# Sliding-window attention on one tile of 128 keys per head, the own half's probabilities masked on VectorE

## What was changed

In a step with two key tiles, columns of the two tiles exclude each other: row `r` may use column `c` of its own tile if `c <= r` and of the tile before if `c > r`. The changed kernel therefore keeps one tile `sc` of 128 columns per head.

- ACT `own_scores` copies the own tile's scores from PSUM to `sc` (a new instruction, 128x512), and DVE overwrites the columns above the row with the scores of the tile before, by a predicated copy (128x512, the mask is the right half of `window`). It replaces the addition of `window` over 128x1024. A first-tile step keeps its addition over 128x512.
- Maximum, exponential and normalising work on 128 columns per head in every step.
- `turn` has 4 transposes in every step and takes the two banks by turns, so it waits for `low_probs(s-2)` in place of `low_probs(s-1)`. `move` is one copy.
- `weigh` multiplies all turned probabilities with the values of the tile before, and the own tile's part of them (`ph[:, 1]`, `pl[:, 1]`) with the difference of the two tiles' values. The number of matmuls is the same, 6. The own part is made by DVE in `low_probs`: a subtraction from PSUM as before, and two multiplications with the 0/1 table `causal`, 128x512 each, with both inputs in SBUF.
- The differences of neighbouring tiles' values are made once per unit: DVE in `low_values` one more subtraction (128x384, with PSUM as a source), POOL `split_steps` three instructions of 128x384, in the iteration after.
- Semaphores of small DVE steps are merged; `largest` of a two-tile step waits for ACT's copy.

```diff
             def turn(s):
                 pe.wait_ge(norm_s, s + 1)
-                if s:
-                    pe.wait_ge(p_low, s)
-                for kt in range(first_tile(s), 2):
-                    for h in range(QG):
-                        last = pe.transpose(turn_bank[kt][:, h * P:(h + 1) * P],
-                                            sc[:, s % 2, h, kt * P:(kt + 1) * P], k.ident[:, :])
+                if s >= 2:
+                    pe.wait_ge(p_low, s - 1)
+                for h in range(QG):
+                    last = pe.transpose(turn_bank[s % 2][:, h * P:(h + 1) * P], sc[:, s % 2, h, :], k.ident[:, :])
                 last.then_inc(p_turned, 1)
...
+                v = t - 1 if two_tiles(s) else t
+                last = product(pe, pvb, (vh[:, v, :], vl[:, v, :]), (flat(ph[:, 0, :, :]), flat(pl[:, 0, :, :])),
+                               True, not two_tiles(s))
+                if two_tiles(s):
+                    pe.wait_ge(step_low, s // BT_ + 1)
+                    b, i = t // BT_, t % BT_ - 1
+                    last = product(pe, pvb, (vsh[:, b, i, :], vsl[:, b, i, :]),
+                                   (flat(ph[:, 1, :, :]), flat(pl[:, 1, :, :])), False, True)
...
             def low_values(u):
...
                 dve.tensor_tensor(vl[:, b * BT_:(b + 1) * BT_, :], bank_of(u, VV).rearrange("p (t d) -> p t d", d=HD),
-                                  plain(vh[:, b * BT_:(b + 1) * BT_, :]), ALU.subtract).then_inc(v_low, 1)
+                                  plain(vh[:, b * BT_:(b + 1) * BT_, :]), ALU.subtract)
+                if u:
+                    dve.wait_ge(step_low, u)
+                dve.tensor_tensor(flat(vs[:, :, :]), bank_of(u, VV)[:, HD:], plain(flat(vh[:, b * BT_:(b + 1) * BT_ - 1, :])),
+                                  ALU.subtract).then_inc(v_low, 1)
             def low_probs(s):
                 dve.wait_ge(p_moved, s + 1)
-                for kt in range(first_tile(s), 2):
-                    last = dve.tensor_tensor(flat(pl[:, kt, :, :]), turn_bank[kt], plain(flat(ph[:, kt, :, :])), ALU.subtract)
-                last.then_inc(p_low, 1)
+                if two_tiles(s):
+                    dve.tensor_tensor(pl[:, 0, :, :], turn_bank[s % 2].rearrange("p (h q) -> p h q", q=P), plain(ph[:, 0, :, :]),
+                                      ALU.subtract).then_inc(p_cut, 1)
+                    dve.tensor_tensor(ph[:, 1, :, :], plain(ph[:, 0, :, :]), allowed, ALU.mult)
+                    dve.wait_ge(p_cut, two_tile_steps(s))
+                    dve.tensor_tensor(pl[:, 1, :, :], plain(pl[:, 0, :, :]), allowed, ALU.mult).then_inc(p_low, 1)
...
             def largest(s):
...
+                if two_tiles(s):
+                    dve.wait_ge(sc_copied, two_tile_steps(s))
+                    dve.copy_predicated(sc[:, s2, :, :], beyond.bitcast(I32), score_bank[:, :, 0:P]).then_inc(masked, 1)
...
+            def own_scores(s):
+                if s >= STEPS or not two_tiles(s):
+                    return
+                act.wait_ge(sc_mm, s + 1)
+                if s >= 2:
+                    act.wait_ge(p_turned, s - 1)
+                act.activation(sc[:, s % 2, :, :], score_bank[:, :, P:2 * P], ACT.Copy).then_inc(sc_copied, 1)
...
                 if 0 <= s - 2:
                     high(s - 2)
+                own_scores(s + 1)
```

More of the change, by code:

```diff
@@ L1621, in ahead_items, with two_tiles, two_tile_steps, rows_of @@
         return (s + 1) // BT_ + 1, ((0,), (1, 2), (3, 4), (VT, VV))[(s + 1) % BT_]
+    def two_tiles(s):
+        return s % BT_ != 0
+    def two_tile_steps(s):
+        return s - s // BT_
+    def rows_of(s, n):
+        return 3 * s + n
+    allowed = k.causal[:, :].unsqueeze(1).broadcast_to([P, QG, P])
     def emit(block, acc_done):
@@ L1799, in _ @@
                 u, items = ahead_items(s)
-                for h in items:
+                rope_add(u, items[0])
+                for h in items[1:]:
                     rope_add(u, h)
+                if t % BT_ == BT_ - 1:
+                    split_steps((s + 1) // BT_)
                 if s >= 0 and t < 4:
@@ L1981, in weigh @@
                     pe.wait_ge(o_low, s)
-                for kt in range(first_tile(s), 2):
-                    last = product(pe, pvb, (vh[:, t - 1 + kt, :], vl[:, t - 1 + kt, :]),
-                                   (flat(ph[:, kt, :, :]), flat(pl[:, kt, :, :])), kt == first_tile(s), kt == 1)
+                v = t - 1 if two_tiles(s) else t
[6 more added lines that the diff above has]
+                                   (flat(ph[:, 1, :, :]), flat(pl[:, 1, :, :])), False, True)
                 last.then_inc(pv_mm, 1)
@@ L2070, in low_probs @@
             def low_probs(s):
                 dve.wait_ge(p_moved, s + 1)
-                for kt in range(first_tile(s), 2):
-                    last = dve.tensor_tensor(flat(pl[:, kt, :, :]), turn_bank[kt], plain(flat(ph[:, kt, :, :])), ALU.subtract)
-                last.then_inc(p_low, 1)
-            def largest(s):
-                w, s2 = keys(s), s % 2
-                dve.wait_ge(sc_mm, s + 1)
-                if s >= 2:
-                    dve.wait_ge(p_turned, s - 1)
-                dve.tensor_tensor(sc[:, s2, :, w], score_bank[:, :, w],
-                                  window[:, w].unsqueeze(1).broadcast_to([P, QG, w.stop - w.start]),
-                                  ALU.add).then_inc(masked, 1)
+                if two_tiles(s):
[4 more added lines that the diff above has]
+                    dve.tensor_tensor(pl[:, 1, :, :], plain(pl[:, 0, :, :]), allowed, ALU.mult).then_inc(p_low, 1)
+                else:
+                    dve.tensor_tensor(flat(pl[:, 0, :, :]), turn_bank[s % 2], plain(flat(ph[:, 0, :, :])),
+                                      ALU.subtract).then_inc(p_low, 1)
@@ L2276, in exponential @@
             def exponential(s):
-                w = keys(s)
-                act.wait_ge(nb_s, s + 1)
+                act.wait_ge(row_s, rows_of(s, 2))
                 for h in range(QG):
-                    last = act.activation(sc[:, s % 2, h, w], sc[:, s % 2, h, w], ACT.Exp, bias=nb[:, s % 2, h:h + 1],
+                    last = act.activation(sc[:, s % 2, h, :], sc[:, s % 2, h, :], ACT.Exp, bias=nb[:, s % 2, h:h + 1],
                                           scale=SCALE, accum_out=sm[:, s % 2, h:h + 1])
@@ L2285, in normalise @@
             def normalise(s):
-                w, s2 = keys(s), s % 2
-                act.wait_ge(rec_s, s + 1)
+                s2 = s % 2
+                act.wait_ge(row_s, rows_of(s, 3))
                 for h in range(QG):
-                    last = act.activation(sc[:, s2, h, w], sc[:, s2, h, w], ACT.Copy, scale=rc[:, s2, h:h + 1])
+                    last = act.activation(sc[:, s2, h, :], sc[:, s2, h, :], ACT.Copy, scale=rc[:, s2, h:h + 1])
                 last.then_inc(norm_s, 1)
@@ L2304, in move @@
                     act.wait_ge(pv_mm, s)
-                for kt in range(first_tile(s), 2):
-                    last = act.activation(flat(ph[:, kt, :, :]), turn_bank[kt], ACT.Copy)
-                last.then_inc(p_moved, 1)
+                act.activation(flat(ph[:, 0, :, :]), turn_bank[s % 2], ACT.Copy).then_inc(p_moved, 1)
+            def own_scores(s):
+                if s >= STEPS or not two_tiles(s):
+                    return
+                act.wait_ge(sc_mm, s + 1)
+                if s >= 2:
+                    act.wait_ge(p_turned, s - 1)
+                act.activation(sc[:, s % 2, :, :], score_bank[:, :, P:2 * P], ACT.Copy).then_inc(sc_copied, 1)
             for m in range(MT):
```

53 lines of the change are left out of this document (35 added, 18 removed).

## The program it belongs to

```python
def _L1_attn_ref(x, wq, wk, wv, wo):      # 32 query heads, 8 key/value heads of 128, window 128
    q, k, v = (x @ wq), (x @ wk), (x @ wv)          # split into heads
    q, k = _rope(q, pos), _rope(k, pos)
    scores = jnp.einsum('bqhgd,bshd->bhgqs', qg, k) * sm_scale
    allowed = (j <= i) & (j > i - SLIDING_WINDOW)   # i: query, j: key
    scores = jnp.where(allowed, scores, neg)
    attn = jax.nn.softmax(scores, axis=-1)
    out = jnp.einsum('bhgqs,bshd->bqhgd', attn, v)
    return out @ wo
```

## The kernel as it stood

| | us |
|---|---|
| median of 3 runs | 2692.08 (2688.4 to 2696.08) |
| the profiled execution | 2692.45 |
| its span, first to last instruction | 2690.7 |
| PE busy in the span | 2558.1 (95%) |
| DVE busy | 1988.1 (74%) |
| ACT busy | 1735.9 (65%) |
| POOL busy | 1163.6 (43%) |

### Profiler output for the unedited kernel

One profiled execution on the slowest core, in us unless ns is written; L12 is line 12 of the kernel. 1 busy time (PEld: TensorE's weight loads), 2 busy tenths in 40 slices (PEclk: granted clock), 3 DMA queues, 4 the chain that ended last, 5 costly groups with the idle time before them and its releaser, 6 DMA issues.

```text
span 2690.7 us, 37993 instructions
## 1 busy us (share of the span) xinstructions
PE 2558.1 (95%) x13359; PEld 2050.6 (76%) x13359; DVE 1988.1 (74%) x2824; ACT 1735.9 (65%) x3515; POOL 1163.6 (43%) x795
## 2 busy tenths in 40 slices
PE   6999999999999999999999997899999999999996
PEld 5687777787777787787787785688778888888874
DVE  4777877877877877877877879644477777777777
ACT  4767667667667667667667667897355555555553
POOL 2645645645646645645645653100432233322312
PEclk9999999999999999999999998999999999999998
DMA  5334334334334334334334333442100111001000
GB/s 168 110 110 137 99 111 137 102 111 136 104 111 132 105 113 134 104 112 137 102 112 136 104 118 98 133 118 71 73 33 8 40 40 40 19 22 40 16 1 32
DMA packets 168908, 244.08 MB, mean 91 GB/s; under 512 B 47632, under 2 KB 115344, under 8 KB 158352
## 3 DMA queue, kind: packets, MB, share of 16 engines
q1 hardware_dynamic: 168720, 241.65, 28.8%
HBM read 236.36 MB, written 5.24 MB: 90 GB/s over the span
## 4 chain that ended last, share of the span: by engine, by line
PE 76%; DVE 12%; issue 4%; POOL 4%; ACT 2%; DMA 0%; SPq 0%; DVEq 0%; POOLq 0%; ACTq 0%
PE mb L92 12%; PE mb L94 11%; PE mb L93 11%; PE bank L92 8%; PE bank L94 8%; PE bank L93 8%; PE pair L1960 3%; PE mb L589 3%; PE mb L601 3%; PE mb L611 2%; DVE tmp L954 2%; POOL uT L874 2%; DVE hs L982 2%; PE bank L1971 2%; PE mb L469 1%
## 5 line engine op out<-in xcount | busy, mean ns | idle before, releaser
L852 POOL TENSOR_TENSOR in_wl<-ring,in_wh 128x512 fp32r<-128x512 f32 x288 | 424.5, 1475 | 581.9 <-ACT in_wh L643 580.8
L92 PE MATMUL mb<-xh,in_wh 128*128 128x512 f32 x1152 | 479.6, 416 | 3.3 <-POOL in_wl L852 1.5
L954 DVE SCALAR_TENSOR_TENSOR tmp<-mb,cw,tmp 128x511 f32<-128x511 f32 (+2 forms) x480 | 357.3, 747 | 138.4 <-ACT tmp L767 126.5
L94 PE MATMUL mb<-xh,in_wl 128*128 128x512 f32 x1152 | 456.7, 396 | 0.0
L93 PE MATMUL mb<-xl,in_wh 128*128 128x512 f32 x1152 | 456.6, 396 | 0.0
L653 ACT ACTIVATE mix<-mix,msmall 128x128 f32<-128x128 f32 x1024 | 306.2, 388 | 48.3 <-DMA mix<-row_decays 48.3
L767 ACT ACTIVATE tmp<-mb,cw 128x512 f32<-128x512 f32 x160 | 124.6, 779 | 274.1 <-PE mb L94 274.1
L1786 POOL TENSOR_TENSOR qk<-ra,rb 128x512 f32<-128x512 f32 x80 | 102.9, 1286 | 448.3 <-DVE rb L2059 448.3
L92 PEld LDWEIGHTS mb<-xh,in_wh 128*128 128x128 f32 x1152 | 218.3, 189 | 57.2 <-issue 14.5
L94 PEld LDWEIGHTS mb<-xh,in_wl 128*128 128x128 f32 x1152 | 217.4, 189 | 52.1
L93 PEld LDWEIGHTS mb<-xl,in_wh 128*128 128x128 f32 x1152 | 218.1, 189 | 47.0 <-issue 4.1
(11 more groups left out here) (272 smaller groups left out, 5982.1 us busy)
## 6 DMA issues: line engine op xcount, KB each, us to landing
ring<-in_w_in SPq DMA_DIRECT2D x288, 256.0 KB, 4.0
mix<-row_decays SPq DMA_DIRECT2D x64, 1024.0 KB, 5.5
tmp<-exp_rows SPq DMA_DIRECT2D x96, 256.0 KB, 4.0
wraw<-in_w_out SPq DMA_DIRECT2D x64, 256.0 KB, 4.7
wqkv<-in_w_qkv SPq DMA_DIRECT2D x8, 1536.0 KB, 6.3
q<-in_codes SPq DMA_DIRECT2D x14, 768.0 KB, 6.5
am<-in_scales SPq DMA_DIRECT2D x28, 384.0 KB, 5.1
wo<-in_w_o SPq DMA_DIRECT2D x8, 1024.0 KB, 4.8
```

The lines of the kernel that those rows point to most:

```text
L92: pe.matmul(out, lh, rh, start=start, stop=False)
L94: return pe.matmul(out, ll, rh, start=False, stop=stop)
L852: pool.tensor_tensor(wl[:, it % 2, :], ring[:, it % RING, :], plain(wh[:, it % 2, :]), ALU.subtract).then_inc(w_low, 1)
L954: ins = dve.scalar_tensor_tensor(out=tmp[:, n % TMP, a:], in0=step_bank[n % 4][:, 0:512 - a], scalar=cw[:, n, TAPS - 1 - a:TAPS - a], in1= ...
```

## Timing with the edit

New time over old: 0.9944, so faster.

The changed kernel takes 2676.71 us (median of 5 runs, 2672.5 to 2679.3) against 2691.1 us for the kernel before on the same chip: ratio 0.9944, 95% interval 0.9928 to 0.9959. The forecast was 2677 us, with a range of 2668 to 2687, and "faster" there meant under 2684; both measurements are under it. The profiled execution took 2677.65 us, with a span of 2675.9.

What follows compares the result with a forecast made beforehand. PE was taken to bound the 594 us middle stretch, with chains of DVE, ACT and PE setting the end. -18.3 + 4.6 + 0 - 1.8 = -15.5 from 2692.45 gave 2676.95, stated as 2677 us, range 2668 to 2687.

Steps and rivals of the forecast that it cites:

- The transposes: PE-bound stretch, 2005 to 2599 us: 168 fewer transposes at 0.109 us each on PE's chain, -18.3 us.
- rival 4: The change does not do what it says, for instance transposes covered by weight loads: 2690 us; chance 0.05.
- DVE against POOL: New multiplications wait for POOL instructions in attention, making PE wait: six heads at 0.7 plus 0.4 for the last, +4.6 us.
- PE waits 0.5 us: Fourth head of `output`: POOL's last `wol` comes late after a shifted rotation, 0.5 us once per head.
- The 0.2 for `ol`: Iteration 18: multiplications meet POOL's two `wl`, so PE waits 0 to 0.6 us for `ol`; taken as 0.2.
- The start: Ahead of the PE-bound stretch: DVE savings against added multiplications, waits and POOL work, 0, between -1.5 and +1.5 us.
- The end: Behind the PE-bound stretch: lighter DVE and ACT steps, about -1.8 us (-4 to +1), plus 0.4 for the last head.
- ACT at nothing: ACT's new copy from PSUM delays `vT`, just in time for PE's transposes: priced at nothing, or 0.3 us per head.
- The predicated copy: DVE ahead of the softmax: taken as 0.68 us, upper bound 1.23 if it passes twice.
- 1: POOL and DVE do not get in each other's way, so the +4.6 goes: 2672 us; chance 0.2.
- 2: DVE's lateness is handed on through `ol`, 7 x 1.7 + 7 x 0.4 = 15 in place of 4.6: 2687 us; chance 0.15.
- 3: DVE sets the pace once its work, blocked time and waits pass 42.39 us per unit: 2714 us; chance 0.05.

Runs made afterwards that it cites:

- t1: Kernel before, with PE turning only one key tile in every step (first key tile's probabilities left out): 2675.76 us, ratio 0.9937.
- t2: Changed kernel with the four transposes of a two-tile step done twice into the same bank: 2692.33 us, ratio 0.9996.
- t3: Changed kernel with both new DVE instructions reading turned probabilities from PSUM, the low part left unmasked: 2671.29 us, ratio 0.9920.
- t5: Changed kernel with only the first of the two multiplications reading the turned probabilities from PSUM: 2671.56 us, ratio 0.9926.
- t4: Changed kernel with POOL's subtractions for `wl` of items 1 and 2 put behind those for `wol`: 2672.53 us, ratio 0.9928.
- t9: Changed kernel without its two multiplications, so the own tile's part is unmasked: 2665.25 us, ratio 0.9894.
- t10: Changed kernel with the first multiplication of a two-tile step done twice: 2693.01 us, ratio 0.9993.

## Review

### Why the prediction came out, and where it did not

- **The transposes, -18.3: right.** t1 alone gave 18.39 in the same 14 units; t2 gave it back (rival 4, no effect, fell).
- **DVE against POOL, +4.6: the kind of wait right, the size wrong.** This is the step that missed. Of "PE waits 0.5 us" per head for `wol`, 0.31 came, and two errors of half a microsecond work against each other in it, which is luck. I had let the two multiplications start as POOL's addition ended and run unhindered for 1.3 us, a shift of 0.95 against PE; what came was a shift of 0.72, of which 0.54 was a wait for POOL that I had not put there (t3 and t5 show that without it the wait of PE goes). On the other side I had left out that the subtraction ahead of them starts 0.6 us earlier (0.44 + 0.15), behind shorter exponentials and a single copy on ACT. The 0.2 for `ol` was 0 in the change; it came, with 0.46, only when `wol` went first (t4). The term measured 576.67 - 575.12 = 1.55 to 6 x 0.31 = 1.9 us for the six heads, where 4.2 stood.
- **The start, 0, between -1.5 and +1.5: missed by a little.** +1.67, again `wol` and the two engines' turns (t4: -3.34 when `wol` goes first).
- **The end, -1.4 (0.4 and -1.8): measured -2.5**, inside its bounds. t9 shows that it holds two large terms: the multiplications alone cost 4.4, so the lighter softmax and the rest give about 6.9. I had read the term from PE's waits for `ol`; these grew by 1.9 us while the stretch got shorter. How the 6.9 us divide was not tried.
- **ACT at nothing: right**, and as close as forecast, 0.2 us between `vT` and its transposes. **The predicated copy** took 0.75 in place of 0.68, the step's subtraction 0.55 for 0.5, POOL's three instructions 0.85 to 1.45, the first of them over the 1.3 I allowed; none of them reached PE in the middle.
- **The sum.** -15.5 was forecast behind `scores(0)` and -17.7 came. The medians differ by 14.4 and 18.9 in the two measurements, mean 16.7. That the first fell on the forecast to 0.3 us is partly luck: the misses of -2.7, +1.7 and -1.1 us add to -2.2, and the profiled execution had 2.9 more in layers that the change does not touch.
- **The rivals.** 1 (no meeting, 2672) fell as a description of the change, but is what t3 measured: 2671.3, and behind `scores(0)` 19.8 us less than before, where its sum had 20.1. 2 (lateness handed on, 1.7 us per head) did not happen in the change; with 0.7 us more, in t10, it came with 2.0 per head over the change (10.47 + 9.74 less 9.87 + 8.32). 3 had the right engine and the wrong point: I let it decide when DVE's work and waits pass the 42.39 us of a unit. t10 loses 13.4 us in the middle at 82% busy, since what counts is the 0.41 us by which `ol` is ahead in one iteration of a head.

### What to carry to other kernels

In this kernel an instruction on DVE with both inputs in SBUF cost its 0.68 us and, where POOL was at work, up to a turn of POOL on top (1.77 us at most). The same data still lay in PSUM, and reading it there took 0.68 us each time and cost nothing in the middle (t5). Price such a meeting at the place where the other engine's queue is full, and by the slack in time of what comes next, not by the engine's busy share: here 82% was too much. When a wait is removed, look at what arrives next behind it: PE came 0.31 us earlier and found the next operand late.
